# A language tower on one core: the clip of the rounded gated input moved from VectorE to GpSimd

## The chip, the cores and the metric

The kernel runs on one core of a Trainium2 chip. A core has five engines with instruction queues of their own: TensorE (PE in the profile, its weight loads PEld), VectorE (DVE), ScalarE (ACT), GpSimd (POOL) and SyncE (SP, which only issues transfers here). They meet through semaphores. The metric is the device time of one execution, in microseconds, as the median over runs.

## The reference

Token embeddings, a linear attention block with its hidden layer, and a gated block whose inputs and weights are rounded to integers. Only the gated block matters here; its input `x` is the normalised output of the layers before, 4096 rows of 256.

```python
QMAX = 127.0
def _act_fake_quant(x, clip_factor):
    scale = sigmoid(clip_factor) * max(abs(x)) / QMAX
    return clip(round(x / scale), -QMAX - 1.0, QMAX) * scale

xq = _act_fake_quant(x, clip_x[0])
gate = einsum('bsh,ih->bsi', xq, _weight_fake_quant(w_gate))   # I = 704, H = 256
up = einsum('bsh,ih->bsi', xq, _weight_fake_quant(w_up))
h = _act_fake_quant(silu(gate) * up, clip_down[0])
out = einsum('bsi,hi->bsh', h, _weight_fake_quant(w_down))
```

## The kernel before

The kernel is written engine by engine: every engine has a program of its own, and semaphores order them (`after(engine, name, count)` waits until the semaphore `name` has reached `count`). The embedding, attention and hidden layers take the first 455 us or so of the span. Then comes the gated stage, then the down projection.

The gated stage takes the 4096 rows in NB = 8 batches of 512 rows. A batch is a tile of 128 partitions by 1024 values (4 groups of rows by 256 columns). The 704 columns of the gate and up products are cut into IC = 6 blocks, the last one of half size. The stage runs in steps t = 0 to 8. In step t the products of batch t - 1 are formed, block by block (i = 0 to 5), while the input of batch t is got ready:

- ScalarE computes `x * (1/scale) + ROUND` into `x3s` (f32, one buffer), which rounds the value (`scale_input`, L910). It does so for batch t + 1 at the end of step t, behind the last silu. For batch 0 it stands at the start.
- GpSimd subtracts ROUND again in place (`whole_pool`, L1533; `xq_whole` counts it). Batch 0 is left out: there VectorE does subtraction and clip (L1350, L1352).
- VectorE clips to -128..127 and narrows to bf16 into `xqb` (L1357; `xq` counts it). In its program this stands in step t ahead of block 1's multiplication. `xqb` is one buffer, so the clip waits for the transposes of the batch before (`xqT_mm`).
- TensorE turns `xqb` with eight 128x128 transposes (L664), ahead of block 4's matmuls of step t.
- ScalarE copies them out of PSUM into `xqT` (two buffers, L923), ahead of block 4's silu of step t. The matmuls of step t + 1 (L679) read it.

For each block i, TensorE forms gate and up (L679) in one of three pairs of PSUM banks, so the matmuls of a block wait for the multiplication three blocks before; ScalarE takes silu of the gate (L928); VectorE multiplies it by up (L1361) and, one block later, takes the largest absolute value of the product (L1343). "Silu 4", "multiplication 4" and "matmul 4" below are those of block i = 4 of a step.

The order on each engine is fixed by its program. `steps` writes the first steps out and puts the others into a loop of two steps each: GpSimd's `whole_pool` has 2 steps written out and 3 pairs in the loop. After the stage GpSimd reduces a maximum over the partitions (L1539) for the scale of the down projection; before it, it does the same for the input's scale (L1527).

Of the kernel before, what the change touches and what calls it, by code (L numbers as in the profile page):

```python
# [9 lines left out]
ALU = mybir.AluOpType  # L10
# [10 lines left out]
QMAX = 127.0  # L21
# [7 lines left out]
def language_tower(nc, x, table, lev_emb, prec_emb, scale_w, freq_adj, comb_w, proj, wqkvT, woT, b_out,  # L29
# [18 lines left out]
    NB = B * S // BT  # L48
# [5 lines left out]
    with ExitStack() as ctx:  # L54
# [5 lines left out]
        def sem(name):  # L60
            if name not in names:
                names[name] = ctx.enter_context(nc.semaphore(name))
            return names[name]

        def after(eng, name, count):

            if not (isinstance(count, int) and count <= 0):
                eng.wait_ge(sem(name), count)

        def live(s, n):  # L70

            return not isinstance(s, int) or 0 <= s < n
# [7 lines left out]
        def steps(eng, total, head, pairs, body):  # L80

            for t in range(head):
                body(t, t % 2)
            with eng.Fori(0, pairs) as r:
                for u in range(2):
                    body(r * 2 + (head + u), (head + u) % 2)
            for t in range(head + 2 * pairs, total):
                body(t, t % 2)
# [27 lines left out]
        def carve(where, shape, dt, parts=P):  # L116
            base = {"work": work, "h": h_all, "x": x_all, "hw": hid_w}[where]
            n = 1
            for v in shape:
                n *= v  # L120
            words = n if dt in (F32, I32) else (n + 1) // 2
            at = room[where]
            room[where] = at + words
            assert room[where] <= base.shape[1], (where, room[where])
            ap = base[0:parts, at:at + words]
            if dt != F32:
                ap = ap.bitcast(dt)
            if len(shape) == 2:
                ap = ap.rearrange("p (a b) -> p a b", a=shape[0])
            if len(shape) == 3:  # L130
                ap = ap.rearrange("p (a b c) -> p a b c", a=shape[0], b=shape[1])
            if len(shape) == 4:
                ap = ap.rearrange("p (a b c d) -> p a b c d", a=shape[0], b=shape[1], c=shape[2])
            return ap
# [144 lines left out]
        x3s = carve("hw", [BK * D], F32)  # L279
        xqb = carve("hw", [BK * D], BF16)  # L280
# [31 lines left out]
        def gated_banks(i):  # L312

            full = [bank2[0][:, 0:512], bank2[0][:, 512:1024], bank2[1][:, 0:512], bank2[1][:, 512:1024],
                    bank1[0][:, :], bank1[1][:, :]]
            return full[2 * (i % 3)], full[2 * (i % 3) + 1]
# [94 lines left out]
        def _(pe):  # L411
# [13 lines left out]
            def job_bank(t, u, name):  # L425

                back, step = JOB_NAMES.index(name) - 4, t
                while True:
                    if back < 0:
                        back += len(JOBS)  # L430
                        step = step - 1
                    if isinstance(step, int) and step < 0:
                        break
                    _, lag, signal, per, nth = JOBS[back]
                    s = step - lag
                    if live(s, B):
                        after(pe, signal, s * per + nth)
                        break
                    back -= 4
                return bank_of(u, name)  # L440
# [515 lines left out]
        def _(dve):  # L956
# [15 lines left out]
            TS, TT, STT = dve.tensor_scalar, dve.tensor_tensor, dve.scalar_tensor_tensor  # L972
# [367 lines left out]
            def largest(s, i):  # L1340

                after(dve, "prod", IC * s + i + 1)
                dve.tensor_reduce(pmax[:, ds(s * IC + i, 1)], work[:, ds(s * PW + i * BT, BT if i < IF else BT // 2)],  # L1343
                                  AX.X, ALU.max, apply_absolute_value=True).then_inc(sem("pmax"), 1)

            def gated_dve(t, u):
                s = t - 1
                if isinstance(t, int) and t == 0:
                    after(dve, "x3s", 1)
                    TS(xqb, x3s, -ROUND, QMAX, ALU.add, ALU.min).then_inc(sem("xq_sub"), 1)  # L1350
                    after(dve, "xq_sub", 1)
                    TS(xqb, xqb, -QMAX - 1.0, None, ALU.max).then_inc(sem("xq"), 1)  # L1352
                for i in range(IC):
                    if i == 1 and not (isinstance(t, int) and t == 0) and live(t, NB):
                        after(dve, "xq_whole", t)
                        after(dve, "xqT_mm", t)
                        TS(xqb, x3s, QMAX, -QMAX - 1.0, ALU.min, ALU.max).then_inc(sem("xq"), 1)  # L1357
                    if live(s, NB):
                        n = BT if i < IF else BT // 2
                        after(dve, "silu", IC * s + i + 1)  # L1360
                        STT(out=work[:, ds(s * PW + i * BT, n)], in0=gated_banks(i)[1][:, 0:n],  # L1361
                            scalar=gscale[:, 1, i:i + 1], in1=silu[:, i % SILUS, 0:n], op0=ALU.mult, op1=ALU.mult
                            ).then_inc(sem("prod"), 1)
                    if live(s, NB) and i > 0:
                        largest(s, i - 1)
                if live(s, NB):
                    largest(s, IC - 1)

            steps(dve, NB + 1, 2, 3, gated_dve)

            dve.wait_ge(sem("pmax"), NB * IC)
# [51 lines left out]
        def _(pool):  # L1423
# [105 lines left out]
            def whole_pool(t, u):  # L1529

                if not isinstance(t, int) or t > 0:
                    after(pool, "x3s", t + 1)
                    pool.tensor_tensor(x3s, x3s, cols[:, 6:7].to_broadcast([P, BK * D]), ALU.subtract  # L1533
                                       ).then_inc(sem("xq_whole"), 1)

            steps(pool, NB, 2, 3, whole_pool)

            pool.wait_ge(sem("pmax_all"), 1)
            pool.partition_all_reduce(qs[:, 7:8], qs[:, 6:7], P, ABSMAX).then_inc(sem("gpmax"), 1)  # L1539
# [48 lines left out]
```

## Time and profile before

| what | value |
|---|---|
| median of 3 runs | 573.87 us |
| fastest and slowest of them | 573.54 and 575.59 us |
| profiled execution | 576.42 us |
| its span, first to last instruction | 574.6 us |
| busy in the span: TensorE, VectorE, ScalarE, GpSimd | 82%, 81%, 68%, 52% |
| mean granted clock of TensorE over the span | 0.954 |

The profile is of one execution. A row of the timeline gives start and duration in us, the engine, the line of the kernel, the operation and its tiles; in brackets stands how long the engine was idle before it and which instruction ended that. An engine can start an instruction a little before the record of the one ahead of it ends, so the distance between two starts can be shorter than a duration.

### The profile page before, as it was taken

Reading aid. Unit: us, or ns where it says so; the run is one execution under the profiler, and the core shown is the slowest. Engines: PE = TensorE matmul, PEld = TensorE weight load, DVE = VectorE, ACT = ScalarE, POOL = GpSimd, SP = SyncE. Lnnn points to the kernel's source line nnn. Section 1 sums busy time; section 2 is a strip of 40 time slices with the busy share of each in tenths; the row PEclk is TensorE's granted clock in tenths of the full one; section 3 lists DMA queues with packets and bytes.
Section 4 is the critical chain, followed back from the end, with each engine's and each line's share of the span. In section 5 each row is a group of like instructions: output and inputs, shape, how many; then the busy total and the mean of one; then the engine's idle time right before and its main releaser. Section 6 shows DMA issues by size and latency. Waiting matters only on the chain. (4 is left out here: it accounts for less than half of the span.)

```text
span 574.6 us, 15583 instructions
## 1 busy us (share of the span) xinstructions
PE 473.6 (82%) x5927; PEld 377.1 (66%) x5932; DVE 466.6 (81%) x988; ACT 393.1 (68%) x605; POOL 297.9 (52%) x343
## 2 busy tenths in 40 slices
PE   0046999999999999969989999999999068774886
PEld 0034787888888888758878898899887033331443
DVE  7836699899999999876576888888887349999697
ACT  1627778888888788858454778676562467774992
POOL 2012458888788888777375557666555312220000
PEclk9998899999999999989999999999999569998599
DMA  5250000000000100000060010010000000000134
GB/s 138 72 178 24 19 22 22 21 18 24 26 22 18 55 0 3 3 20 21 1 198 20 19 38 19 21 38 19 20 1 2 1 1 1 0 0 0 38 110 147
DMA packets 17458, 20.10 MB, mean 35 GB/s; under 512 B 2389, under 2 KB 14466, under 8 KB 17410
## 3 DMA queue, kind: packets, MB, share of 16 engines
q1 hardware_dynamic: 17410, 19.46, 10.7%
q8 instruction: 30, 0.49, 0.3%
q14 instruction: 18, 0.15, 0.1%
HBM read 11.05 MB, written 4.21 MB: 27 GB/s over the span
## 5 line engine op out<-in xcount | busy, mean ns | idle before, releaser
L1130 DVE SCALAR_TENSOR_TENSOR work<-work,bank 128x1024 f32<-128x1024 f32 x64 | 76.5, 1216 | 18.7 <-ACT work L757 17.0
L859 ACT ACTIVATE work<-bank,b_c 128x256 f32<-128x256 f32 x128 | 52.5, 469 | 51.4 <-PE bank L415 51.4
L415 PE MATMUL bank<-work,hid_w 128*128 128x256 f16 x768 | 86.5, 273 | 1.0 <-DVE work L1139 0.8
L415 PE MATMUL bank<-hid_w,work 128*128 128x256 f16 x768 | 86.3, 273 | 0.0
L415 PEld LDWEIGHTS bank<-work,hid_w 128*128 128x128 f16 x768 | 74.9, 98 | 10.1 <-DVE work L1139 1.1
L415 PEld LDWEIGHTS bank<-hid_w,work 128*128 128x128 f16 x768 | 75.1, 98 | 8.6
L1451 POOL TENSOR_TENSOR rstd<-veps,mhalf 128x2 f32<-128x2 f32 x64 | 51.4, 812 | 35.8 <-DVE veps L1269 31.0
L757 ACT ACTIVATE work<-bank,cols 128x1024 f32<-128x1024 f32 x32 | 33.9, 1111 | 32.7 <-PE bank L532 32.7
L1238 DVE TENSOR_TENSOR work<-work 128x1024 f16<-128x1024 f32 x32 | 44.0, 1375 | 12.6 <-ACT work L864 12.6
L415 PE MATMUL bank<-work,wqkv_hl 128*128 128x256 f16 x384 | 48.9, 279 | 4.9 <-DVE work L1151 4.9
L415 PEld LDWEIGHTS bank<-work,wqkv_hl 128*128 128x128 f16 x384 | 37.1, 100 | 15.4 <-DVE work L1151 5.3
L1494 POOL TENSOR_TENSOR work<-work 128x1024 f16<-128x1024 f32 x16 | 34.1, 2132 | 19.3 <-ACT work L763 19.3
L697 PE MATMUL bank<-wdT,x_all 128*128 128x256 bf16 (+1 forms) x192 | 32.3, 311 | 12.3 <-DVE x_all L1388 7.1
L928 ACT ACTIVATE wqkv_hl<-bank,gscale 128x512 f32<-128x512 f32 (+1 forms) x48 | 30.8, 653 | 15.9 <-PE bank L679 15.3
L1515 POOL TENSOR_TENSOR work<-work,gamma_r 128x512 f32<-128x512 f32 x16 | 28.9, 1805 | 18.3 <-DVE work L1297 18.3
L679 PE MATMUL bank<-hid_w,wgT 128*128 128x512 bf16 (+1 forms) x110 | 28.0, 365 | 11.9 <-DVE work L1361 10.3
L1361 DVE SCALAR_TENSOR_TENSOR work<-bank,gscale,wqkv_hl 128x512 f32 (+3 forms) x48 | 33.4, 697 | 5.3 <-ACT wqkv_hl L928 5.3
L498 PE MATMUL bank<-tab_hl,work 128*128 128x256 f16 x128 | 21.1, 292 | 17.4 <-DVE work L1123 17.4
L697 PEld LDWEIGHTS bank<-wdT,x_all 128*128 128x128 bf16 (+1 forms) x192 | 17.6, 106 | 27.0 <-issue 17.4
L763 ACT ACTIVATE work<-work 128x1024 f16<-128x1024 f32 x32 | 34.5, 1077 | 1.1 <-DVE work L1130 1.1
L1533 POOL TENSOR_TENSOR hid_w<-hid_w,cols 128x1024 f32<-128x1024 f32 x7 | 13.3, 1894 | 41.8 <-ACT hid_w L910 41.8
L749 ACT ACTIVATE work<-bank,cols 128x1024 f32<-128x1024 f32 x32 | 33.9, 1111 | 1.2 <-PE bank L487 0.8
(213 smaller groups left out, 1157.7 us busy)
## 6 DMA issues: line engine op xcount, KB each, us to landing
work<-x_all SPq DMA_DIRECT2D x16, 256.0 KB, 2.4
out_h<-x_all SPq DMA_DIRECT2D x7, 512.0 KB, 2.9
tokb<-in_x SPq DMA_DIRECT2D x16, 128.0 KB
tokb<-in_x SPq DMA_DIRECT2D x16, 122.0 KB
x_all<-in_w1T SPq DMA_DIRECT2D x1, 1024.0 KB, 4.9
x_all<-in_w2T SPq DMA_DIRECT2D x1, 1024.0 KB, 7.5
h_all<-in_wqkvT SPq DMA_DIRECT2D x1, 768.0 KB, 7.6
work<-in_w_down SPq DMA_DIRECT2D x1, 704.0 KB, 6.4
```

The source lines that it names most:

```text
L415: mm = pe.matmul(dst, lhs[a], rhs[b], start=first and n == 0, stop=last and n == 2)
L697: return pe.matmul(bank2[u][:, k * D:(k + 1) * D], lhs, rhs, start=start, stop=stop)
L749: A(kfeat[u][k].rearrange("p a n -> p (a n)"), bank2[k][:, :], ACT.Exp, bias=cols[:, 5:6]).then_inc(sem("kexp"), 1)
L757: A(feat[2 + k].rearrange("p a n -> p (a n)"), bank2[k][:, :], ACT.Exp, bias=cols[:, 5:6]).then_inc(sem("qexp"), 1)
L763: A(qf[0][:, 4 * k:4 * k + 4, :], feat[2 + k], ACT.Copy).then_inc(sem("qf_hi"), 1)
L859: A(hid[k][:, g, :], bank2[k][:, g * S:(g + 1) * S], ACT.Gelu, scale=1.0 / WEIGHT_UP, bias=b1_c[:, c:c + 1]).then_inc(sem("gelu"), 1)
L928: A(silu[:, i % SILUS, 0:n], gated_banks(i)[0][:, 0:n], ACT.Silu, scale=gscale[:, 0, i:i + 1]).then_inc(sem("silu"), 1)
L1130: STT(out=f, in0=f, scalar=1.0, in1=bank2[k][:, :], op0=ALU.min, op1=ALU.max).then_inc(sem(name), 1)
L1238: TT(hid_hl[w][1][:, 4 * k:4 * k + 4, :], hid[k], hid_hl[w][0][:, 4 * k:4 * k + 4, :], ALU.subtract).then_inc(sem("hid_lo"), 1)
L1361: STT(out=work[:, ds(s * PW + i * BT, n)], in0=gated_banks(i)[1][:, 0:n], scalar=gscale[:, 1, i:i + 1], in1=silu[:, i % SILUS, 0:n], op0=A ...
L1451: pool.tensor_tensor(rstd[:, (n - 1) % 2, :], veps[:, (n - 1) % 2, :], mhalf[:, :], ALU.pow).then_inc(sem(f"rstd{n}"), 1)
L1494: pool.tensor_tensor(qf[1][:, 4:8, :], feat[3], qf[0][:, 4:8, :], ALU.subtract).then_inc(sem("qf_lo1"), 1)
```

## The change

The clip and the narrowing to bf16 of batches 1 to 7 leave VectorE's program and stand in GpSimd's, right behind the subtraction of the same batch, with the waits that they need. The operation is the same (minimum with 127, maximum with -128, bf16 output). GpSimd's eight steps are written out one after another, in place of two written out and a loop of three pairs.

```diff
--- before
+++ after
@@ gated_dve
                 for i in range(IC):
-                    if i == 1 and not (isinstance(t, int) and t == 0) and live(t, NB):
-                        after(dve, "xq_whole", t)
-                        after(dve, "xqT_mm", t)
-                        TS(xqb, x3s, QMAX, -QMAX - 1.0, ALU.min, ALU.max).then_inc(sem("xq"), 1)
                     if live(s, NB):
@@ whole_pool
                     after(pool, "x3s", t + 1)
                     pool.tensor_tensor(x3s, x3s, cols[:, 6:7].to_broadcast([P, BK * D]), ALU.subtract
                                        ).then_inc(sem("xq_whole"), 1)
-
-            steps(pool, NB, 2, 3, whole_pool)
+                    after(pool, "xq_whole", t)
+                    after(pool, "xqT_mm", t)
+                    pool.tensor_scalar(xqb, x3s, QMAX, -QMAX - 1.0, ALU.min, ALU.max).then_inc(sem("xq"), 1)
+
+            for t in range(NB):
+                whole_pool(t, t % 2)
```

## Rows read from the trace of the kernel before

**Rows 1.** The page: busy us, share of the span and instructions of each engine.

```profile
PE 473.6 (82%) x5927; PEld 377.1 (66%) x5932; DVE 466.6 (81%) x988; ACT 393.1 (68%) x605; POOL 297.9 (52%) x343
```

**Rows 2.** Windows: length, busy us of PE, PEld, DVE, ACT, POOL; clock, DMA, GB/s.

```profile
488.50:496.00 7.50, 5.91 (x39) 2.40 (x36) 7.50 (x14) 5.70 (x9) 1.89 (x1) 1.00 0.00 0
```

**Rows 3.** Timeline of VectorE, two multiplications of the gated stage.

```profile
482.24 0.74 DVE L1361 SCALAR_TENSOR_TENSOR work<-bank,gscale,wqkv_hl 128x512 f32 x1
...
493.63 0.74 DVE L1361 SCALAR_TENSOR_TENSOR work<-bank,gscale,wqkv_hl 128x512 f32 x1
```

**Rows 4.** Timeline of all engines, one step of the gated stage.

```profile
489.16 1.23 ACT L910 ACTIVATE hid_w<-x_all,cols,qs 128x1024 f32 x1
...
490.47 1.89 POOL L1533 TENSOR_TENSOR hid_w<-hid_w,cols 128x1024 f32<-128x1024 f32 x1 [5.68 <-ACT hid_w L910]
...
493.03 0.68 DVE L1357 TENSOR_SCALAR hid_w<-hid_w 128x1024 bf16<-128x1024 f32 x1
...
494.05 0.61 PE L664 MATMUL bank<-identb,hid_w 128*128 128x128 bf16 x8
...
494.83 1.02 ACT L923 ACTIVATE hid_w<-bank 128x1024 bf16<-128x1024 bf16 x1
...
495.74 1.10 ACT L928 ACTIVATE wqkv_hl<-bank,gscale 128x512 f32<-128x512 f32 x2
...
496.73 1.23 ACT L910 ACTIVATE hid_w<-x_all,cols,qs 128x1024 f32 x1
```

**Rows 5.** Timeline of all engines, steps 0 and 1 of the stage.

```profile
463.82 0.43 DVE L1352 TENSOR_SCALAR hid_w<-hid_w 128x1024 bf16<-128x1024 bf16 x1
...
464.40 1.01 PE L664 MATMUL bank<-identb,hid_w 128*128 128x128 bf16 x8 [3.48 <-DVE hid_w L1352]
...
467.69 1.90 POOL L1533 TENSOR_TENSOR hid_w<-hid_w,cols 128x1024 f32<-128x1024 f32 x1 [7.67 <-ACT hid_w L910]
...
470.16 0.69 ACT L928 ACTIVATE wqkv_hl<-bank,gscale 128x512 f32<-128x512 f32 x1 [0.96 <-PE bank L679]
...
470.88 0.75 DVE L1361 SCALAR_TENSOR_TENSOR work<-bank,gscale,wqkv_hl 128x512 f32<-128x512 f32 x1 [0.30 <-ACT wqkv_hl L928]
...
471.99 0.61 PE L664 MATMUL bank<-identb,hid_w 128*128 128x128 bf16 x8
...
473.68 1.05 ACT L928 ACTIVATE wqkv_hl<-bank,gscale 128x512 f32<-128x512 f32 x2
...
474.61 1.25 ACT L910 ACTIVATE hid_w<-x_all,cols,qs 128x1024 f32<-128x1024 f32 x1
```

**Rows 6.** Groups of GpSimd, shapes apart: count, busy us, mean ns, idle before.

```profile
L1494 POOL TENSOR_TENSOR work<-work 128x1024 f16<-128x1024 f32 x16 | 34.1, 2132 | 19.3 <-ACT work L763 19.3
...
L1472 POOL TENSOR_SCALAR work<-work,rstd,nmr 128x256 f32<-128x256 f32 x32 | 17.5, 554 | 0.4 <-POOL nmr L1445 0.4
L1445 POOL TENSOR_SCALAR nmr<-mv,rstd 128x1 f32<-128x1 f32 x64 | 16.0, 265 | 5.6 <-POOL rstd L1451 5.6
...
L1424 POOL MEMSET work<- 128x512 f32 x1 | 0.5, 525 | 0.3 <-POOLq L1582 0.3
...
L1582 POOL MEMSET const-float32-1.0<- 128x1 f32 x1 | 0.1, 99 | 0.0
```

**Rows 7.** Line 1533 (minimum, median, maximum ns) and its second instruction.

```profile
L1533 POOL TENSOR_TENSOR hid_w<-hid_w,cols x7: 1893/1894/1896, 467.7 to 513.2; 128x1024 f32<-128x1024 f32 x7
...
475.94 1.89 POOL L1533 TENSOR_TENSOR hid_w<-hid_w,cols 128x1024 f32<-128x1024 f32 x1 [6.36 <-ACT hid_w L910]
```

**Rows 8.** Timeline of GpSimd, two passes, the second reading the first's result.

```profile
441.36 1.27 POOL L1515 TENSOR_TENSOR work<-work,gamma_r 128x512 f32<-128x512 f32 x1 [0.92 <-DVE work L1297]
442.71 1.27 POOL L1517 TENSOR_TENSOR work<-work,beta_r 128x512 f32<-128x512 f32 x1
```

**Rows 9.** Waits of GpSimd: us in total, times, longest.

```profile
POOL qs L1539 <- DVE qs L1372: 15.0, 1, 15.0
...
POOL qs L1527 <- issue: 5.9, 1, 5.9
```

## The prediction

> **What bounds the kernel now.** I read the page's busy shares first: VectorE is busy for 81% of the span, GpSimd for 52% [rows 1]. The table by windows then gives the gated stage, where the change is made: in 7.50 us VectorE is busy for all 7.50, at a granted clock of 1.00, with TensorE at 5.91, ScalarE at 5.70 and GpSimd at 1.89 [rows 2]. So VectorE sets the pace there, and one step of the stage lasts 7.57 us, from one L910 to the next (489.16 to 496.73) [rows 4].
>
> The timeline comes next, for what the clip holds up. In the step shown, ScalarE starts the rounded input (L910) at 489.16, GpSimd's subtraction starts at 490.47 and ends at 492.36, and the clip on VectorE starts only at 493.03, since it stands in line behind a multiplication. The transposes start at 494.05, ScalarE's copy of them (L923) at 494.83, the last two silus at 495.74, and the next L910 at 496.73 [rows 4]. This is a circle: L910 of one batch, subtraction, clip, transposes, L923, the silus 4 and 5, L910 of the next batch. It has to close once in each step, because ScalarE's order puts L923 ahead of silu 4 and L910 behind silu 5. At present it has room to spare: 0.67 us lie between the subtraction's end and the clip's start. The question is whether it still closes within a step when the clip is on GpSimd.
>
> **Removed from VectorE.** Seven clips go. One takes 0.60 us of VectorE's line (its start at 493.03 to the next start at 493.63), less than its duration of 0.68 [rows 3, 4]. The first of the seven frees nothing: behind it VectorE waits 0.30 us for silu 1 anyway, which ends at 470.85, and the next multiplication starts at 470.88 [rows 5]. So at most 6 x 0.60 = 3.6 us can be won, with a step of 6.97 us.
>
> **Added to GpSimd.** Seven one-input passes over 128x1024 f32 into bf16, two operations each. The trace shows none, so their cost X is bounded by near rows [rows 6]. The nearest is L1472, also one input and two operations: 0.554 us for 256 elements, while L1445 takes 0.265 us for one. That is 1.13 ns an element, and X = 0.265 + 1023 x 0.00113 = 1.42 us. Below lies a fill: 0.525 us for 512 elements and 0.099 for one, so 0.83 ns each and 0.95 us for 1024. Above lies the pass with two inputs and 16-bit output over 128x1024 (L1494), 2.13 us. I take 1.42, as the form is that of L1472; what min, max and the bf16 rounding add is unknown, and I keep both ends. VectorE should not stretch the passes: the seven subtractions took 1.893 to 1.896 us each, six of them beside a VectorE that never paused [rows 2, 7].
>
> The Trainium skill, "GPSIMD Engine Reference", section 3.1, has a body of at most two operations bound by its port at 1.03 cycles an element; at the 1.2 GHz that it gives this is 0.88 us for 1024, and with a fixed part of 0.27 an estimate of 1.15 us, by which the sum below would be -2.4 us. The rows of L1472 are slower than that rule, and I go by them.
>
> **The circle with the clip on GpSimd.** Term by term: L910 to the subtraction's start 1.31 (489.16 to 490.47) and the subtraction 1.89 [rows 4]; GpSimd's wait for its own result 0.08 (442.63 to 442.71) [rows 8], taken as 0.10 for the two waits; X; the hand-over to the first transpose 0.15 (464.25 to 464.40) [rows 5]; first transpose to L923 0.78 (494.05 to 494.83); L923 to silu 4 0.91 (494.83 to 495.74) [rows 4]; silu 4 to L910 0.93, from the one step in which VectorE was not yet behind (473.68 to 474.61) [rows 5]. The sum is 6.07 + X, and 7.49 us with X = 1.42. A step is then the longer of 6.97 and 7.49: the circle takes over as the bound, and a step shrinks by 0.08 and not by 0.60.
>
> Now the steps in turn. In the first, GpSimd has the clip done at 469.59 + 0.10 + 1.42 = 471.11, ahead of the transposes at 471.99: nothing moves [rows 5]. In the second, the subtraction ends at 477.83 [rows 7], so L923 starts at 477.83 + 0.10 + X + 0.15 + 0.78 = 478.86 + X, silu 4 another 0.91 later, and multiplication 4 another 0.72 later, as at silu 1 of the first step (470.16 to 470.88) [rows 5]. That is 480.49 + X = 481.91, against 482.24 now [rows 3], and wins 0.33. The other five steps with a transfer win 0.08 each, 0.40 in all. The last step has neither clip nor transposes in either kernel, and VectorE carries its lead through to the end. The sum is (X - 1.75) + 5 (X - 1.50) = 6X - 9.25 = -0.7 us, and never below -3.6.
>
> **Waits, and what queues behind them.** Ahead of the clip GpSimd waits for its own subtraction (priced) and for the transposes of the batch before, over long since. Behind the clip stand only the next subtraction, which now has 5.68 us of idle time ahead of it [rows 4], and the all-reduce L1539, which waits 15.0 us [rows 9]; both cover 1.5 us. TensorE will wait ahead of the transposes, with matmuls 4 and 5 behind them; it has 1.6 us idle in a step [rows 2], so what stands ahead of them is taken as done. ScalarE will wait at L923, with silus 4, 5 and L910 behind it, and VectorE at multiplication 4, some 0.5 us a step. Writing GpSimd's steps out is costed at nothing: its issue lies under those idle stretches, and without that cover only the 0.1 us of the inner wait is at stake. No DMA moves.
>
> **Rivals.** (1) The clip runs at the rate of a fill, X = 0.95. The circle is 7.02 and the sum -3.5 us: 570.3. From X under 1.06 the gain is over 0.5%. For it: one input, one output and VectorE's quiet port. Against: L1472. Chance 0.20.
> (2) The other side: the circle overshoots, because min, max or the rounding cost GpSimd as much as a second input, X = 2.13. The step is 8.20 us and the sum +3.5 us: 577.4. It decides from X = 2.02; any loss begins at 1.54. For it: L1494 also narrows to 16 bits. Against: here no second input is read. Chance 0.13.
> (3) GpSimd loads code ahead of its first clip. It stood 5.9 us ahead of the all-reduce L1527 for what the profile calls issue [rows 9], and goes back to ordinary passes after it. Were such a hole to come between the first subtraction and the first clip, the first transposes would be late by 5.9 + 1.42 + 0.10 + 0.15 - (471.99 - 469.59) = 5.2 us [rows 5], and with the gains of the later steps the sum is about +4.4 us: 578.3. Against it: no row shows a hole between two kinds of ordinary pass. The Trainium skill, "GPSIMD Engine Reference", section 2.1, has the first call of freshly loaded code pay about 6 us. Chance 0.05.
>
> **The numbers.** The profiled execution took 576.42 us, of which 574.6 are the span, and would become 575.7; the median of the runs shown is 573.87, and the same sum gives 573.1. About 0.5%, or 2.9 us, is what a measurement can tell from no change. The likeliest case, X between 1.06 and 2.02, holds 0.62 and stays within that. Faster is rival 1, 0.20; slower are rivals 2 and 3, 0.18. The range from X = 0.98 (-3.4) to X = 2.06 (+3.1), 570.5 to 577.0, leaves out the last part of rival 1, most of rival 2 and rival 3.
>
> **What will show it.** Right: the clip on GpSimd at 1.3 to 1.6 us; VectorE no longer at 7.50 of 7.50 but waiting for ScalarE's silu some 0.5 us a step; TensorE's transposes waiting for GpSimd; L910 starting every 7.4 to 7.6 us. Wrong: a VectorE still without waits and a step near 7.0 (rival 1), a step of 8 us or more (rival 2), a hole of several us ahead of the first clip (rival 3), or subtractions well over 1.9 us, which would mean that GpSimd and VectorE do disturb each other.

## The result and the profile after

The changed kernel takes 571.88 us (median of 10 runs, 569.31 to 574.93) against 574.06 us of the kernel before (10 runs, 573.46 to 576.11). The ratio is 0.9936, with a 95% interval of 0.9915 to 0.9956: faster by 0.6%. 573.1 us, no measurable change, was forecast. The medians lie only 2.18 us apart, less than the stage gained below; they mix runs whose mean granted clock of TensorE differs. At 0.952, three runs of the changed kernel took 572.08 to 572.45 us, and seven of the kernel before, timed with the experiments, 575.66 to 575.90: 3.6 us less between their medians.

The profiled execution has a span of 569.9 us. The gated stage, from its first L910 to the reduction over all products, lasts 524.99 - 460.61 = 64.38 us, against 529.76 - 461.75 = 68.01 before: 3.63 us less, which is the whole of what the prediction said could be won at most. (The span is shorter by another 1.14 us ahead of the stage, in code that the change does not touch. The profiles of this study enter the stage anywhere from 460.6 to 464.2 us, so stages are compared below and not spans.)

The page's busy line: VectorE is busy 4.7 us less, GpSimd 6.9 us more [rows 1].

```profile
PE 474.2 (83%) x5932; PEld 376.8 (66%) x5932; DVE 461.9 (81%) x981; ACT 392.4 (69%) x605; POOL 304.8 (53%) x350
```

One step by windows (length; busy us of PE, PEld, DVE, ACT, POOL; clock): VectorE is busy for all of it, as in [rows 2], but the step is 7.01 us long.

```profile
480.35:487.36 7.01, 6.07 (x38) 2.36 (x36) 7.01 (x13) 5.66 (x10) 2.93 (x2) 1.00 0.01 2
```

The timeline of the same step, to be read beside [rows 4]. The line numbers have moved: L1529 is the subtraction, L1533 the clip, L1357 the multiplication.

```profile
480.35 1.26 ACT L910 ACTIVATE hid_w<-x_all,cols,qs 128x1024 f32<-128x1024 f32 x1
...
481.69 1.89 POOL L1529 TENSOR_TENSOR hid_w<-hid_w,cols 128x1024 f32<-128x1024 f32 x1 [3.97 <-ACT hid_w L910]
...
483.04 1.40 DVE L1357 SCALAR_TENSOR_TENSOR work<-bank,gscale,wqkv_hl 128x512 f32 x2
...
483.67 1.04 POOL L1533 TENSOR_SCALAR hid_w<-hid_w 128x1024 bf16<-128x1024 f32 x1
...
484.76 0.45 PEld L664 LDWEIGHTS bank<-identb,hid_w 128*128 128x128 bf16 x8 [0.39 <-POOL hid_w L1533]
484.76 0.62 PE L664 MATMUL bank<-identb,hid_w 128*128 128x128 bf16 x8
...
485.51 1.02 ACT L923 ACTIVATE hid_w<-bank 128x1024 bf16<-128x1024 bf16 x1
...
486.43 1.04 ACT L928 ACTIVATE wqkv_hl<-bank,gscale 128x512 f32<-128x512 f32 x2
...
487.36 1.25 ACT L910 ACTIVATE hid_w<-x_all,cols,qs 128x1024 f32 x1
...
487.45 0.74 DVE L1357 SCALAR_TENSOR_TENSOR work<-bank,gscale,wqkv_hl 128x512 f32 x1
...
490.01 0.74 DVE L1357 SCALAR_TENSOR_TENSOR work<-bank,gscale,wqkv_hl 128x512 f32 x1
```

Multiplications 0 and 1 now stand back to back (the 1.40 us row), where the clip stood between them. From L910 to L910 it is 7.01 us, and the circle closes in it with nothing to spare: the transposes start 0.05 us behind the clip's end (484.71), and it is GpSimd that they waited for. VectorE's own line is 6.97 us (multiplication 0 starts at 483.04, and in the next step at 490.01). So circle and line differ by only 0.03 us. It is the line that sets the time: VectorE has no idle time in the step, and silu 4 (486.43, some 0.7 us long) is done 0.3 us before VectorE comes to multiplication 4 at 487.45. The 0.03 us by which the circle falls behind in each step does not use that up in six steps. VectorE's timeline from the multiplication of block 5 in step 1 to that in step 8, 48.82 us for seven steps of 6.97:

```profile
474.75 0.47 DVE L1357 SCALAR_TENSOR_TENSOR work<-bank,gscale,wqkv_hl 128x256 f32<-128x256 f32 x1
...
523.57 0.47 DVE L1357 SCALAR_TENSOR_TENSOR work<-bank,gscale,wqkv_hl 128x256 f32<-128x256 f32 x1
```

GpSimd's groups, shapes apart (count, busy us, mean ns, idle before): the clip takes 1.039 us, not 1.42, and the subtraction is what it was [rows 6, 7].

```profile
L1529 POOL TENSOR_TENSOR hid_w<-hid_w,cols 128x1024 f32<-128x1024 f32 x7 | 13.2, 1892 | 32.8 <-ACT hid_w L910 32.8
L1533 POOL TENSOR_SCALAR hid_w<-hid_w 128x1024 bf16<-128x1024 f32 x7 | 7.3, 1039 | 0.6
```

### The profile page after: what moved, and what is told of

Read it like the earlier page. It is cut to its first block and busy times, and to the rows that moved or that the text cites. A ratio compares the mean times of both kernels' runs of the same rounds, so it can differ in the third digit from the quotient of the medians.

```text
span 569.9 us, 15569 instructions
## 1 busy us (share of the span) xinstructions
PE 474.2 (83%) x5932; PEld 376.8 (66%) x5932; DVE 461.9 (81%) x981; ACT 392.4 (69%) x605; POOL 304.8 (53%) x350
## 5 line engine op out<-in xcount | busy, mean ns | idle before, releaser
L1357 DVE SCALAR_TENSOR_TENSOR work<-bank,gscale,wqkv_hl 128x512 f32 (+3 forms) x48 | 32.7, 694 | 5.9 <-ACT wqkv_hl L928 5.9
L1436 POOL TENSOR_TENSOR veps<-mv,eps_ln 128x2 f32<-128x2 f32 x32 | 6.4, 201 | 54.1 <-DVE mv L1198 52.3
```

## The experiments

Theory A, from the trace after: a step of the gated stage lasts as long as the longer of VectorE's line (6.97 us without the clip, 7.57 with it) and the circle (5.96 us + X, where X is the time from the start of GpSimd's clip to its end). The rivals were that the gain comes from writing GpSimd's steps out (W), that only VectorE's line counts and GpSimd's work is hidden (B), and that the circle still bounds the changed kernel (C). Ratios are against the kernel before, with 95% intervals. The first edit is made to the kernel before, the others to the changed kernel unless the text says otherwise; `...` stands for lines left out.

**Steps written out, nothing else.**

```diff
-            steps(pool, NB, 2, 3, whole_pool)
+            for t in range(NB):
+                whole_pool(t, t % 2)
```

> The clip stays on VectorE; only GpSimd's steps are written out. Theory A (the gain is VectorE's freed 0.60 us a step): no change, ratio 0.998 to 1.002, a step of 7.57 us, VectorE without a wait. Rival W (writing the steps out is the gain, through GpSimd's issue): ratio near 0.994, a step near 6.98 us.

Measured: ratio 1.0004 (0.9982 to 1.0026), the stage 529.79 - 461.81 = 67.98 us, as before. Timeline of ScalarE, the start of two steps:

```profile
481.62 1.23 ACT L910 ACTIVATE hid_w<-x_all,cols,qs 128x1024 f32<-128x1024 f32 x1
...
489.19 1.23 ACT L910 ACTIVATE hid_w<-x_all,cols,qs 128x1024 f32 x1
```

The step is 7.57 us. W falls. The reverse, the clip on GpSimd inside its loop, was not tried.

**No clip at all.** The kernel leaves the clip of batches 1 to 7 out, and GpSimd's subtraction writes bf16.

```diff
-                    pool.tensor_tensor(x3s, x3s, cols[:, 6:7].to_broadcast([P, BK * D]), ALU.subtract
-                                       ).then_inc(sem("xq_whole"), 1)
-                    after(pool, "xq_whole", t)
                     after(pool, "xqT_mm", t)
-                    pool.tensor_scalar(xqb, x3s, QMAX, -QMAX - 1.0, ALU.min, ALU.max).then_inc(sem("xq"), 1)
+                    pool.tensor_tensor(xqb, x3s, cols[:, 6:7].to_broadcast([P, BK * D]), ALU.subtract
+                                       ).then_inc(sem("xq"), 1)
```

> GpSimd's subtraction writes bf16 straight to the transposes' input; the clip of batches 1 to 7 is left out altogether, on both engines. Theory A: VectorE's line of 6.98 us a step is the bound with the change and without any clip, so the time is that of the changed kernel, about -3.6 us, ratio 0.994, a step of 6.98 us although the circle is about 1.1 us shorter. Rival C (the circle at 7.00 us is what bounds the changed kernel, and it hides a further gain): a step clearly under 6.9 us and a ratio under 0.992.

Measured: ratio 0.9958 (0.9931 to 0.9984). The step is 6.97 us by ScalarE's timeline:

```profile
491.37 1.25 ACT L910 ACTIVATE hid_w<-x_all,cols,qs 128x1024 f32 x1
...
498.34 1.25 ACT L910 ACTIVATE hid_w<-x_all,cols,qs 128x1024 f32 x1
```

With the circle 1.1 us shorter the step is still 6.97, so VectorE's line is a bound in its own right. The clip on GpSimd costs nothing against no clip: seven steps of VectorE's line take 48.81 us here (478.80 to 527.61) and 48.82 in the changed kernel.

**The clip twice.**

```diff
                     after(pool, "xqT_mm", t)
+                    pool.tensor_scalar(xqb, x3s, QMAX, -QMAX - 1.0, ALU.min, ALU.max).then_inc(sem("xq_first"), 1)
+                    after(pool, "xq_first", t)
                     pool.tensor_scalar(xqb, x3s, QMAX, -QMAX - 1.0, ALU.min, ALU.max).then_inc(sem("xq"), 1)
```

> The clip on GpSimd is done twice in a row, so X = 1.04 + 0.09 + 1.04 = 2.17 us. Theory A with the circle of the changed kernel, 5.96 + X = 8.13 us a step: the second step is late by X - 1.86 and five more by X - 1.61 each, together 6X - 9.9 = +3.1 us against before, ratio 1.005; VectorE waits about 1.1 us a step for silu 4. Rival B (VectorE's line alone counts, what GpSimd does in its idle time is hidden): -3.6 us, ratio 0.994, a step of 6.98 us.

Measured: ratio 1.0073 (1.0053 to 1.0093); the stage 532.71 - 461.33 = 71.38 us, 3.37 more than before, where 3.1 was expected. One step by windows:

```profile
482.63:490.75 8.12, 6.16 (x38) 2.37 (x37) 7.06 (x13) 5.73 (x9) 3.97 (x3) 1.00 0.00 0
```

VectorE's timeline, multiplication 4 in that step:

```profile
490.65 0.75 DVE L1357 SCALAR_TENSOR_TENSOR work<-bank,gscale,wqkv_hl 128x512 f32 x1 [1.06 <-ACT wqkv_hl L928]
```

The step is 8.12 us (8.13 expected), VectorE is idle for 1.06 of it, waiting for silu 4, and GpSimd for more than half. B falls: an engine busy for 3.97 us of 8.12 sets the pace.

**The clip and half a clip.** As above, the first pass over 512 elements.

```diff
+                    pool.tensor_scalar(xqb[:, 0:512], x3s[:, 0:512], QMAX, -QMAX - 1.0, ALU.min, ALU.max
+                                       ).then_inc(sem("xq_first"), 1)
+                    after(pool, "xq_first", t)
```

> Half a tile is clipped once more on GpSimd, ahead of the whole clip. A pass over 512 elements is put at 0.5 to 0.6 us, so X = 1.63 to 1.73 us, near what the prediction took as the point of no gain. Theory A: a step of 7.6 to 7.7 us, 6X - 9.9 = -0.1 to +0.5 us, ratio 1.000 to 1.001. Rival B: -3.6 us, ratio 0.994, a step of 6.98 us.

Measured: ratio 1.0019 (0.9995 to 1.0044), the stage 1.0 us longer than before, where at most 0.5 was expected: 0.6 us of it lies ahead of the third L910, where TensorE's granted clock was lower than before (0.81 against 0.87 from 468 to 478 us). GpSimd's groups:

```profile
L1536 POOL TENSOR_SCALAR hid_w<-hid_w 128x1024 bf16<-128x1024 f32 x7 | 7.3, 1039 | 0.6
L1533 POOL TENSOR_SCALAR hid_w<-hid_w 128x512 bf16<-128x512 f32 x7 | 4.3, 612 | 0.6
```

X is 0.612 + 0.09 + 1.039 = 1.74 us, and the step is 7.69 (482.74 to 490.43), as 5.96 + X = 7.70 has it. By this sum the step of the kernel before, 7.57 us, is reached at X = 1.61; the prediction's terms put it at 1.50. The two rows also give the pass: (1039 - 612) / 512 = 0.834 ns an element and 0.185 us besides; the rate is that of the fill in [rows 6].

**Seven passes in GpSimd's idle time**, behind the last clip of the changed kernel: why did L1472 mislead? Each pass ran once.

```diff
+            pool.wait_ge(sem("xqT_mm"), NB)
...
+                    lambda: pool.tensor_scalar(xqb, x3s, QMAX, -QMAX - 1.0, ALU.min, ALU.max),
+                    lambda: pool.tensor_scalar(x3s, x3s, QMAX, -QMAX - 1.0, ALU.min, ALU.max),
+                    lambda: pool.tensor_scalar(x3s, x3s, 1.0, 0.5, ALU.mult, ALU.add),
+                    lambda: pool.tensor_scalar(x3s, x3s, cols[:, 2:3], cols[:, 5:6], ALU.mult, ALU.add),
...
```

> The changed kernel, and seven passes on GpSimd in its idle time after the last clip, each waiting for the one before: clip to bf16, clip to f32, multiply and add with constants, the same with scalars read from columns (each over 128x1024 f32), the last two forms over 128x256, and constants over 128x1. They tell apart why L1472 misled the prediction. Theory F (columns as scalars cost a larger fixed part, the rate is 0.83 ns an element in all): 1.04, 1.04, 1.04, about 1.19, about 0.55, about 0.40 us, under 0.2. Rival R (the form with columns has the slower rate of 1.13 ns): the fourth at 1.42. Rival O (f32 output is slower): second and third at 1.3 to 1.4. Rival M (multiply and add are slower than min and max): third at 1.3 to 1.4, second at 1.04. The time should be that of the changed kernel.

Timeline of GpSimd, in that order:

```profile
515.37 1.04 POOL L1541 TENSOR_SCALAR hid_w<-hid_w 128x1024 bf16<-128x1024 f32 x1 [0.76 <-PE bank L664]
516.49 1.04 POOL L1542 TENSOR_SCALAR hid_w<-hid_w 128x1024 f32<-128x1024 f32 x1
517.62 1.05 POOL L1543 TENSOR_SCALAR hid_w<-hid_w 128x1024 f32<-128x1024 f32 x1
518.77 1.20 POOL L1544 TENSOR_SCALAR hid_w<-hid_w,cols 128x1024 f32<-128x1024 f32 x1
520.07 0.56 POOL L1545 TENSOR_SCALAR hid_w<-hid_w,cols 128x256 f32<-128x256 f32 x1
520.72 0.41 POOL L1546 TENSOR_SCALAR hid_w<-hid_w 128x256 f32<-128x256 f32 x1
521.21 0.19 POOL L1547 TENSOR_SCALAR hid_w<-hid_w 128x1 f32<-128x1 f32 x1
```

Theory F holds. Output type and these operations make no difference. Two scalars read from columns cost 0.15 us together (1.20 against 1.05, 0.56 against 0.41), and the rate is the same: (1.20 - 0.56) / 768 = 0.83 ns. With constants the three sizes lie on one line: 0.19 us for one element, 0.41 for 256, 1.05 for 1024. So a size of one element does not mislead by itself. L1445 was not a smaller L1472: in the kernel L1472 multiplies and adds with two columns, while L1445 multiplies twice, with one column and the constant -1. The fixed part of the form of L1472 is 0.35 us by the sizes 256 and 1024, and not the 0.265 of L1445. With half of the 0.15 us for its one column, L1445 would take 0.19 + 0.08 = 0.27 us; this is an estimate, and no run has a form with one column.

**Three reductions in place of six**, each over two neighbouring blocks, on the changed kernel, to bring VectorE's line below the circle.

```diff
-                    if live(s, NB) and i > 0:
-                        largest(s, i - 1)
-                if live(s, NB):
-                    largest(s, IC - 1)
+                    if live(s, NB) and i in (2, 4, 5):
+                        largest(s, i - 2 if i < 5 else 4)
...
```

> The changed kernel with VectorE's six reductions of a step (L1343) taken as three over two blocks each. VectorE's line should fall by 3 x 0.06 to about 6.8 us a step, under the circle of 7.00. Theory A: the step stays at 7.00 and VectorE waits some 0.2 us for silu 4, so the time is that of the changed kernel, ratio 0.993 to 0.994. Rival B (VectorE's line alone counts): a step of 6.8 us, some 1.4 us less than the changed kernel, ratio 0.991.

Measured: ratio 0.9999 (0.9978 to 1.0019); the step is 7.47 us. Both expectations missed. The timeline of a step:

```profile
497.29 1.26 ACT L910 ACTIVATE hid_w<-x_all,cols,qs 128x1024 f32 x1
...
499.60 0.95 DVE L1343 TENSOR_REDUCE pmax<-work  x1
...
500.47 2.06 DVE L1358 SCALAR_TENSOR_TENSOR work<-bank,gscale,wqkv_hl 128x512 f32 x3
...
500.61 1.04 POOL L1532 TENSOR_SCALAR hid_w<-hid_w 128x1024 bf16<-128x1024 f32 x1
501.27 0.61 PE L679 MATMUL bank<-hid_w,wgT 128*128 128x512 bf16 x2 [0.72 <-DVE work L1358]
...
502.15 0.61 PE L664 MATMUL bank<-identb,hid_w 128*128 128x128 bf16 x8
...
504.76 1.26 ACT L910 ACTIVATE hid_w<-x_all,cols,qs 128x1024 f32 x1
```

The clip is done at 501.65, but the transposes start only at 502.15: ahead of them in TensorE's line stands matmul 3, which waited 0.72 us for multiplication 0, and that for the long reduction. A second circle (silu 4, multiplication 4, a reduction, multiplication 5, a reduction, multiplication 0, matmul 3, transposes, L923) had become the longest.

**Two passes of one input in place of subtraction and clip.**

```diff
-                    pool.tensor_tensor(x3s, x3s, cols[:, 6:7].to_broadcast([P, BK * D]), ALU.subtract
-                                       ).then_inc(sem("xq_whole"), 1)
-                    after(pool, "xq_whole", t)
                     after(pool, "xqT_mm", t)
-                    pool.tensor_scalar(xqb, x3s, QMAX, -QMAX - 1.0, ALU.min, ALU.max).then_inc(sem("xq"), 1)
+                    pool.tensor_scalar(xqb, x3s, -ROUND, QMAX, ALU.add, ALU.min).then_inc(sem("xq_whole"), 1)
+                    after(pool, "xq_whole", t)
+                    pool.tensor_scalar(xqb, xqb, -QMAX - 1.0, None, ALU.max).then_inc(sem("xq"), 1)
```

> The changed kernel with GpSimd's subtraction of two inputs (1.89 us) and clip (1.04) replaced by two passes of one input: subtract and minimum into bf16, then maximum in place. At 1.04 us each the circle falls from 7.00 to 6.15 us. Theory A: VectorE's line of 6.97 us stays the bound, ratio 0.993 to 0.994, TensorE no longer waits for GpSimd ahead of the transposes. Rival C (the circle bounded the changed kernel): a step under 6.9 us, ratio under 0.992.

Measured: ratio 1.0484 (1.0458 to 1.0511), steps of about 12 us. GpSimd's groups:

```profile
L1530 POOL TENSOR_SCALAR hid_w<-hid_w 128x1024 bf16<-128x1024 f32 x7 | 25.5, 3641 | 39.0 <-ACT hid_w L910 39.0
L1532 POOL TENSOR_SCALAR hid_w<-hid_w 128x1024 bf16<-128x1024 bf16 x7 | 19.4, 2774 | 0.6
```

Two passes of the same form as the clip take 3.64 and 2.77 us. Both theories missed, by the price of the passes: the circle becomes 5.96 - 1.89 + 3.64 + 2.77 = 10.5 us. The rest of the 12 is TensorE's clock. Windows of one step, TensorE first waiting, then busy (length; busy us of PE, PEld, DVE, ACT, POOL; clock):

```profile
504.00:508.00 4.00, 2.10 (x8) 0.62 (x8) 4.00 (x8) 2.35 (x4) 3.92 (x2) 1.00 0.00 0
508.00:510.40 2.40, 0.00 (x0) 0.00 (x0) 1.34 (x3) 0.00 (x0) 2.40 (x1) 0.63 0.00 0
510.40:512.50 2.10, 2.05 (x11) 1.27 (x12) 0.00 (x0) 0.89 (x1) 0.00 (x0) 0.50 0.00 0
```

It waits 3.77 us for GpSimd, and comes back at a granted clock of 0.50, the lower of its two levels (1.2 GHz). First transpose to L923, L923 to silu 4 and silu 4 to L910 then take 1.16, 1.62 and 1.38 us in place of 0.75, 0.91 and 0.92: another 1.6, together 12.0.

The next kernel has the same two passes, and moves multiplication 0 besides (its edit is told further down); its time says only that the passes are slow.

> As the two passes, and multiplication 0 of each batch also leaves VectorE: ScalarE copies and scales up of block 0 out of PSUM (about 0.6 us more on ScalarE), and GpSimd multiplies it with silu 0 (1.16 to 1.3 us by its passes over 128x512 with two inputs). VectorE's line falls by 0.65 to 6.33 us a step, the circle is 6.15 and ScalarE's own work about 6.1. Theory A: a step of 6.3 to 6.5 us, and 6 x 1.15 + 0.65 = about 7.5 us less than before, ratio 0.987. Rival: the new hand-overs (TensorE's bank of block 3 waits for ScalarE's copy) take it back and the step stays near 7.0, ratio 0.993.

Measured: ratio 1.0512 (1.0488 to 1.0536), with the same two groups at 3.641 and 2.774 us. Inconclusive on multiplication 0.

**Six more passes**, to see what is slow.

```diff
...
+                    lambda: pool.tensor_scalar(x3s, x3s, 1.0, QMAX, ALU.add, ALU.min),
+                    lambda: pool.tensor_scalar(x3s, x3s, -QMAX - 1.0, None, ALU.max),
+                    lambda: pool.tensor_scalar(xqb, xqb, QMAX, -QMAX - 1.0, ALU.min, ALU.max),
+                    lambda: pool.tensor_scalar(xqb, x3s, 1.0, 0.5, ALU.mult, ALU.add),
+                    lambda: pool.tensor_scalar(x3s, x3s, 0.5, None, ALU.add),
+                    lambda: pool.tensor_scalar(x3s, x3s, 1.0, 0.5, ALU.add, ALU.mult)):
...
```

> The changed kernel, and six more passes on GpSimd behind its last clip, each over 128x1024 and waiting for the one before: add then minimum f32, maximum alone f32, minimum then maximum bf16 to bf16, multiply then add f32 to bf16, add alone f32, add then multiply f32. They ask why add with minimum into bf16 took 3.64 us and a maximum alone on bf16 2.77, where minimum with maximum takes 1.04. Theory P (certain pairs of operations run at one element in 0.83 ns, others at a slow general rate): first 3.5 or more whatever the output, third and fourth 1.04, second and fifth 2.5 or more. Rival N (bf16 is what is slow, but for the one pair): first, second and fifth near 1.04, third and fourth 2.7 to 3.6. As the passes may run past the stage's end, the time may be up to 8 us longer and is not compared.

```profile
514.71 3.67 POOL L1541 TENSOR_SCALAR hid_w<-hid_w 128x1024 f32<-128x1024 f32 x1 [0.76 <-PE bank L664]
518.47 2.79 POOL L1542 TENSOR_SCALAR hid_w<-hid_w 128x1024 f32<-128x1024 f32 x1
521.34 1.04 POOL L1543 TENSOR_SCALAR hid_w<-hid_w 128x1024 bf16<-128x1024 bf16 x1
522.46 1.04 POOL L1544 TENSOR_SCALAR hid_w<-hid_w 128x1024 bf16<-128x1024 f32 x1
523.59 2.77 POOL L1545 TENSOR_SCALAR hid_w<-hid_w 128x1024 f32<-128x1024 f32 x1
526.45 1.05 POOL L1546 TENSOR_SCALAR hid_w<-hid_w 128x1024 f32<-128x1024 f32 x1
```

Theory P holds, N falls: what counts is the pair of operations, not the type. Minimum with maximum, multiply with add and add with multiply take 1.04 to 1.05 us; add with minimum 3.67; one operation alone 2.77 to 2.79.

**A subtraction of one input**, from a fast pair.

```diff
-                    pool.tensor_tensor(x3s, x3s, cols[:, 6:7].to_broadcast([P, BK * D]), ALU.subtract
-                                       ).then_inc(sem("xq_whole"), 1)
+                    pool.tensor_scalar(x3s, x3s, 1.0, -ROUND, ALU.mult, ALU.add).then_inc(sem("xq_whole"), 1)
```

> The changed kernel with GpSimd's subtraction of two inputs (1.89 us) replaced by multiply by 1 and add -ROUND with constants, in place in f32, 1.05 us by the measured passes. The circle falls from 7.00 to 6.16 us. Theory A: VectorE's line of 6.97 us stays the bound, a step of 6.97 us, ratio 0.993 to 0.994, TensorE no longer waits for GpSimd ahead of the transposes. Rival C (the circle bounded the changed kernel): a step under 6.9 us, ratio under 0.992.

Measured: ratio 0.9954 (0.9929 to 0.9978); the pass took 1.045 us, and TensorE shows no wait for GpSimd any more. ScalarE's timeline:

```profile
490.24 1.26 ACT L910 ACTIVATE hid_w<-x_all,cols,qs 128x1024 f32 x1
...
497.22 1.26 ACT L910 ACTIVATE hid_w<-x_all,cols,qs 128x1024 f32 x1
```

The step is 6.98 us with the circle 0.84 shorter, against 7.00. C falls: a shorter circle wins nothing, since VectorE's line is 6.97 us a step here too.

**Multiplication 0 off VectorE**, on that kernel: room on ScalarE and GpSimd is spent on the engine that binds.

```diff
@@ ScalarE, behind the silu
+                        if i == 0:
+                            A(up0, gated_banks(i)[1][:, 0:n], ACT.Identity, scale=gscale[:, 1, i:i + 1],
+                              bias=small[:, 61:62]).then_inc(sem("up0"), 1)
@@ GpSimd, step t, behind the clip
+                    pool.tensor_tensor(work[:, s * PW:s * PW + BT], up0, silu0, ALU.mult).then_inc(sem("prod0"), 1)
@@ VectorE
-                    if live(s, NB):
+                    if live(s, NB) and i > 0:
...
+                    if live(s, NB) and i == 4:
+                        largest(s, 0)
```

The waits that change with it, on TensorE, ScalarE and VectorE, are not shown.

> As the subtraction of one input, and multiplication 0 of each batch leaves VectorE: ScalarE copies and scales up of block 0 out of PSUM (about 0.6 us more on ScalarE a step), and GpSimd multiplies it with silu 0 (1.27 us). VectorE's line falls by 0.65 to 6.33 us a step, the circle is 6.16, ScalarE's own work about 6.1. Theory A: a step of 6.3 to 6.5 us, about 7.5 us less than before, ratio 0.987. Rival: the new hand-overs take it back, a step near 7.0, ratio 0.993.

Measured: ratio 0.9917 (0.9884 to 0.9949), a step of 6.80 us, where 6.3 to 6.5 was expected. VectorE's timeline in one step:

```profile
484.95 0.75 DVE L1368 SCALAR_TENSOR_TENSOR work<-bank,gscale,wqkv_hl 128x512 f32 x1 [0.36 <-ACT wqkv_hl L935]
```

That is multiplication 2, waiting for silu 2. Its matmul needs the bank that multiplication 5 of the step before frees, and that stood behind the reduction of block 0. Last, that reduction was put one place later:

```diff
+                    if live(s, NB) and i == 5:
+                        largest(s, 0)
                     if live(s, NB) and i > 1:
                         largest(s, i - 1)
-                    if live(s, NB) and i == 4:
-                        largest(s, 0)
```

> As the run before it, whose step was 6.80 us with VectorE busy for 6.44 of it: the largest value of block 0 is taken behind multiplication 5 and no longer ahead of it, so that multiplication 5 frees its bank 0.6 us sooner for matmul 2 of the next step. Theory A (VectorE waited 0.36 us a step for silu 2, late because matmul 2 waited for multiplication 5): the wait goes, a step of 6.4 to 6.5 us, about 7 us less than before in all, ratio 0.987 to 0.989. Rival: the wait moves to another silu and the step stays at 6.8 us, ratio 0.991 to 0.992.

Measured: 567.38 us, ratio 0.9852 (0.9817 to 0.9888). ScalarE's timeline (L914 is the rounded input here):

```profile
495.00 1.25 ACT L914 ACTIVATE hid_w<-x_all,cols,qs 128x1024 f32 x1
...
501.31 1.26 ACT L914 ACTIVATE hid_w<-x_all,cols,qs 128x1024 f32 x1
```

The step is 6.31 us, a little below the 6.4 to 6.5 expected, and VectorE's line is again without a wait. This kernel is faster than the kernel before and than the changed one.

## Why the prediction was wrong

**The step that failed is the price X of the clip on GpSimd**: 1.42 us was taken, 1.039 measured. Everything behind it followed from that. The sum at X = 1.04 is 6 x 1.04 - 9.25 = -3.0 us by the prediction's own formula, and the stage gained 3.63; the 0.6 us between them are the circle's other terms, 0.11 us in each of six steps. The forecast said "the circle takes over as the bound". In the changed kernel it does not: the circle takes 7.00 us, and VectorE's line of 6.97 goes on without a wait. What came true is nearly rival 1, a pass at the rate of a fill, which had a chance of 0.20; its threshold of 1.06 was met by 0.02 us. The measured 571.88 us lies within the range of 570.5 to 577.0 since its low end allowed for X = 0.98, and not because the likeliest case came true.

The price came from L1472 and L1445 [rows 6], taken as two sizes of one form. They are two forms: L1472 has two scalars from columns, L1445 one and a constant, and another pair of operations. So 1.13 ns an element was read where the rate is 0.83, and 0.265 us where the fixed part is 0.35 with two columns, and 0.19 with constants, as the clip has them.

The Trainium skill, "GPSIMD Engine Reference", section 3.1, has 1.03 cycles an element for a body of at most two operations; at its 1.2 GHz this gives an estimate of 0.86 ns, against 0.834 measured. For this pair of operations the trace agrees, and the prediction was wrong to set the rule aside. For other passes the runs differ from it, and they decide: 3.67 us for add with minimum over the same 1024 elements, 2.77 to 2.79 for one operation alone.

**The circle's other terms.** 6.07 + X was taken, 5.96 + X measured: the hand-over to TensorE takes 0.05 and not 0.15, the rest is within 0.03. The 0.15 had been read from VectorE's hand-over in step 0, at a granted clock of 0.50; which of the two made it longer is not shown. The form of the bound, the longer of line and circle, held in five kernels: 6.97 us for VectorE's line where the circle was shorter (no clip, and the subtraction of one input) or 0.03 longer (the changed kernel), and steps of 7.69 and 8.12 us where it was 7.70 and 8.13.

**The first step** moved nothing, as predicted: from the stage's first L910 to multiplication 1 it is 469.74 - 460.61 = 9.13 us, and 9.13 before [rows 5]. The six others won 0.60 each, which is 3.6 of the 3.63.

**The waits.** TensorE's transposes wait for GpSimd, as predicted (six times, from 0.37 us at the first to 0.49 at the last). VectorE's wait of 0.5 us a step did not come. Writing the steps out costs nothing, as predicted. That what stands ahead of the transposes on TensorE could be taken as done holds for the changed kernel; with the reductions in pairs it does not, and matmul 3 decides.

**The other rivals.** GpSimd's first clip starts 0.09 us behind its subtraction (468.44 to 468.53), so the hole of rival 3 did not come. The overshoot of rival 2 was not met by this pair of operations; add with minimum, at 3.64 us, would have gone far past it.

## What to carry to other kernels

When work leaves the busiest engine for an idle one, the gain is bounded twice: by the line of the engine that is relieved and by every circle of waits that the work stands in. A share of busy time says nothing of the second; GpSimd was idle for more than half of the step that it made 8.12 us long. Price an operation on GpSimd from rows of one form at two sizes well apart, with the same pair of operations and the same kind of scalars, and follow the next circle before moving anything that lies on it.

## What the runs showed of the hardware

- GpSimd's passes with two constants over 128x1024: minimum with maximum, multiply with add, add with multiply 1.04 to 1.05 us (the first two with f32 or bf16 written, minimum with maximum also with bf16 read); add with minimum 3.64 to 3.67; one operation alone 2.77 to 2.79. A subtraction written as multiply by 1 and add took 1.045 us, against 1.89 with a second input.
- Two scalars read from columns added 0.15 us to a pass, at 256 and at 1024 elements alike (0.56 against 0.41, 1.20 against 1.05).
- The subtraction took 1.89 us and the clip 1.04 in all steps of the changed kernel, in six of them beside a VectorE that was busy throughout: no disturbance between the two engines was seen here.
- The first steps of the stage vary from profile to profile: TensorE's granted clock is 0.50 (its lower level, 1.2 GHz) from 459 to 468 us in all of them, and between 0.68 and 0.94 on average in the 10 us after that. In the steps of 12 us it fell from 1.00 to 0.50 while TensorE waited 3.77 us for GpSimd; in those of 8.12 us it stayed at 1.00.
